# Last attention of a four-layer kernel: element passes over whole pairs of heads, the correction split by columns, value products of four heads together

**Trace summary.** One profiled execution on the slowest core, in us unless ns is written; L12 is line 12 of the kernel. 1 busy time (PEld: TensorE's weight loads), 2 busy tenths in 40 slices (PEclk: granted clock), 3 DMA queues, 4 the chain that ended last, 5 costly groups with the idle time before them and its releaser, 6 DMA issues. The chain is left out here.

```text
span 719.9 us, 13692 instructions; the slowest of 8 cores (707.5 to 719.9 us)
## 1 busy us (share of the span) xinstructions
PE 613.4 (85%) x5368; PEld 424.5 (59%) x5368; DVE 449.5 (62%) x1056; ACT 294.3 (41%) x614; POOL 224.5 (31%) x198
## 2 busy tenths in 40 slices
PE   3899999979688898898949896789897779889887
PEld 2676767648566777687915555645454434445444
DVE  5786758726714524352877754568555498898965
ACT  1276566612235353521123232223224467667631
POOL 2323071001101111120133340033324468797550
PEclk9899999968878999998979999779998879999999
DMA  6800000001000000000000000000000333333101
GB/s 179 272 4 2 2 2 2 2 0 46 1 2 1 3 1 2 2 2 1 1 0 1 2 0 1 0 2 0 1 0 23 115 94 111 94 115 97 59 1 30
DMA packets 16223, 22.88 MB, mean 32 GB/s; under 512 B 1776, under 2 KB 12400, under 8 KB 16032
## 3 DMA queue, kind: packets, MB, share of 16 engines
q1 hardware_dynamic: 14320, 21.09, 9.6%
q10 hardware_dynamic: 1840, 0.92, 0.4%
HBM read 18.33 MB, written 3.67 MB: 31 GB/s over the span
## 5 line engine op out<-in xcount | busy, mean ns | idle before, releaser
L2442 POOL TENSOR_TENSOR att_w_fix<-att_miss,att_w 128x512 f32<-128x512 f32 x48 | 65.8, 1384 | 27.3 <-DVE att_w L2399 27.3
L1708 ACT ACTIVATE att_prob<-bank,att_low 128x256 f32<-128x256 f32 x128 | 50.1, 474 | 14.7 <-DVE att_low L1558 11.8
L1558 DVE TENSOR_REDUCE att_low<-bank 128x4 f32<-128x1024 f32 x32 | 39.1, 1223 | 23.8 <-PE bank L1797 23.8
L2118 PE MATMUL bank<-att_q_rows,att_k_rows 72*128 72x256 bf16 x256 | 39.1, 284 | 15.1 <-DVE att_miss L2388 8.3
L2721 POOL TENSOR_TENSOR att_moved<-att_masked,att_low 128x392 f32<-128x392 f32 x16 | 13.5, 841 | 105.9 <-DVE att_low L2652 105.9
L2118 PEld LDWEIGHTS bank<-att_q_rows,att_k_rows 72*128 72x128 bf16 x256 | 22.1, 100 | 37.0 <-issue 15.7
L2874 PE MATMUL bank<-fold_vo,att_aT 128*128 128x128 f32 x256 | 35.2, 305 | 7.6 <-issue 4.4
L1791 PE MATMUL bank<-att_k,att_q_heads 64*64 64x256 f32 x512 | 40.2, 389 | 1.4 <-DVE att_q_steps L1516 0.7
L2085 ACT ACTIVATE att_inv<-bank 128x512 f32<-128x512 f32 x64 | 34.8, 597 | 12.5 <-PE bank L2118 12.5
L2874 PEld LDWEIGHTS bank<-fold_vo,att_aT 128*128 128x128 f32 x256 | 34.0, 218 | 9.6 <-issue 8.3
L2256 ACT ACTIVATE att_th<-bank 128x512 f32<-128x512 f32 x24 | 14.3, 596 | 59.8 <-PE bank L2327 53.0
(11 more groups left out here) (414 smaller groups left out, 1425.4 us busy)
## 6 DMA issues: line engine op xcount, KB each, us to landing
att_q_rows<-parts_dram SPq DMA_DIRECT2D x48, 96.0 KB
att_k_rows<-parts_dram SPq DMA_DIRECT2D x48, 96.0 KB
parts_dram<-att_parts SPq DMA_DIRECT2D x7, 384.0 KB, 2.5
wqkv<-in_L_attn_w_qkv_dram SPq DMA_DIRECT2D x1, 1536.0 KB, 10.9
const<-in_const_dram SPq DMA_DIRECT2D x1, 588.0 KB, 5.7
wd<-in_L_ffn_Wd_dram SPq DMA_DIRECT2D x1, 576.0 KB, 8.9
ffn_raw_int<-in_ffn_w_dram SPq DMA_DIRECT2D x1, 576.0 KB, 4.3
x_all<-in_L_attn_x_dram ACTq DMA_DIRECT2D x2, 256.0 KB, 4.6
```

The lines of the kernel that those rows point to most:

```text
L1558: dve.tensor_reduce(low[:, u % 2, :], unit_b[u % 2].rearrange("p half two c -> p (half two) c"), AX.X, ALU.max, negate=True).then_inc(low_ ...
L1708: last = act.activation(prob[:, u % 2, two, half, :], unit_b[u % 2][:, half, two, :], ACT.Exp, bias=low[:, u % 2, 2 * half + two:2 * half ...
L2118: last = pe.matmul(banks[e][:, j * S:(j + 1) * S], k_rows[:, kind, 2 * p + e, j * P:(j + 1) * P], q_rows[:, kind, 2 * p + e, :], start=Tru ...
L2442: pool.tensor_tensor(flat(w_fix[:, place % 4]), miss[:, n % 4, :], flat(w[:, n % 6]), ALU.mult).then_inc(w_pool.sem, 1)
```

**Starting point.**

| | before |
|---|---|
| median of 3 runs | 721.77 us (715.82 to 722.22) |
| the profiled execution's own time | 721.77 us |
| its span (slowest core) | 719.9 us |
| spans of the 8 cores | 707.5 to 719.9 us |
| TensorE, VectorE, ScalarE, GpSimd busy in the span | 613.4, 449.5, 294.3, 224.5 us |
| the same from 590 to 690 us, most of this attention's loop | 90.1, 89.9, 67.9, 78.1 us |
| granted clock of TensorE in the five fifths of it | 1.00, 0.91, 0.91, 1.00, 1.00 |

**Task.**

```
q, k = elu(q) + 1, elu(k) + 1                       # per head: 256 tokens x 8
num  = einsum('bhid,bhjd->bhij', rope(q), rope(k))  # 256 x 256
den  = einsum('bhid,bhjd->bhij', q, k)              # 256 x 256
out  = einsum('bhij,bhjd->bhid', num / den, v)      # then @ w_out + b_out
```

**Patch.**

- A pair's denominators lie in two adjacent banks, and so do its numerators. The logarithm, the exponential, `miss` and `w` are each one instruction over 1,024 columns for both heads, instead of two over 512. All heads have the same scaling.
- The correction is split by columns: GpSimd makes `w_fix` for the first 768 columns of every pair, VectorE corrects the last 256 in place, after the next pair's `miss`.
- The value products come for four heads at once: at even pairs the first terms (8 products), at odd pairs the second terms (6 products), one group of 32 columns after the other.
- `inv` and `miss` hold three pairs (before: two), `w` four (before: three). `th` and `hid` of the feed-forward ahead use the memory of `miss` and `w`.

```diff
-                act.activation(inv[:, n % 4, :], den_b[n % DEN][:, :], ACT.Ln).then_inc(logged.sem, 1)
-            for e in range(2):
-                n = t * HEADS + 2 * p + e
-                act.wait_ge(logged.sem, n + 1)
-                act.activation(inv[:, n % 4, :], inv[:, n % 4, :], ACT.Exp, scale=-1.0).then_inc(inverted.sem, 1)
+            n = t * PAIRS + p
+            if n >= 3:
+                act.wait_ge(roughed.sem, n - 2)
+            act.activation(inv[:, n % 3, :], den_b[n % 2], ACT.Ln).then_inc(logged.sem, 1)
+            act.wait_ge(logged.sem, n + 1)
+            act.activation(inv[:, n % 3, :], inv[:, n % 3, :], ACT.Exp, scale=-1.0).then_inc(inverted.sem, 1)
...
             if n >= 2:
-                pe.wait_ge(missed.sem, 2 * (n - 1))
-            products(pe, t, p, 0, [den_b[(2 * n + e) % DEN] for e in range(2)], den_ps)
+                pe.wait_ge(missed.sem, n - 1)
+            products(pe, t, p, 0, den_b[n % 2], den_ps)
...
+                def misses(n):
+                    dve.wait_ge(inverted.sem, n + 1)
+                    if n >= 3:
+                        dve.wait_ge(w_pool.sem, n - 2)
+                    dve.scalar_tensor_tensor(out=miss[:, n % 3, :], in0=den_b[n % 2], scalar=-0.5, in1=inv[:, n % 3, :],
+                                             op0=ALU.mult, op1=ALU.mult).then_inc(missed.sem, 1)
+
+                def weights(n):
+                    dve.wait_ge(num_ps.sem, n + 1)
+                    if n >= 4:
+                        dve.wait_ge(w_pool.sem, n - 3)
+                        dve.wait_ge(first_used.sem, (n - 4) // 2 + 1)
+                    dve.scalar_tensor_tensor(out=w[:, n % 4, :], in0=num_b, scalar=-2.0, in1=inv[:, n % 3, :],
+                                             op0=ALU.mult, op1=ALU.mult).then_inc(roughed.sem, 1)
+
+                def fixed(n):
+                    dve.wait_ge(roughed.sem, n + 1)
+                    dve.scalar_tensor_tensor(out=w[:, n % 4, POOLED:], in0=miss[:, n % 3, POOLED:], scalar=1.0, in1=w[:, n % 4, POOLED:],
+                                             op0=ALU.add, op1=ALU.mult).then_inc(w_dve.sem, 1)
+
                 def turn(t, nxt):
                     for p in range(PAIRS):
...
+                        n = t * PAIRS + p
+                        misses(n)
+                        if n >= 1:
+                            fixed(n - 1)
+                        weights(n)
...
-                            pool.tensor_tensor(flat(w_fix[:, place % 4]), miss[:, n % 4, :], flat(w[:, n % 6]), ALU.mult).then_inc(w_pool.sem, 1)
+                        n = t * PAIRS + p
+                        pool.wait_ge(roughed.sem, n + 1)
+                        if n >= 4:
+                            pool.wait_ge(second_used.sem, (n - 4) // 2 + 1)
+                        pool.tensor_tensor(w_fix[:, n % 4, :], miss[:, n % 3, 0:POOLED], w[:, n % 4, 0:POOLED], ALU.mult).then_inc(w_pool.sem, 1)
...
+                def first_terms(four):
+
+                    t, m = four // MEMBERS, four % MEMBERS
+                    pe.wait_ge(roughed.sem, 2 * four + 2)
...
+                    for j in range(N):
+                        for grp in (0, 2, 1, 3):
+                            pair, e = 2 * four + grp // 2, grp % 2
+                            if (j, grp) == (1, 1):
+                                pe.wait_ge(w_dve.sem, 2 * four + 2)
+                            last = value_product(t, m, grp, j, w[:, pair % 4, (2 * e + j) * S:(2 * e + j + 1) * S],
+                                                 start=(m == 0 and j == 0), stop=False)
+                    last.then_inc(first_used.sem, 1)
+
+                def second_terms(four):
+
+                    t, m = four // MEMBERS, four % MEMBERS
+                    pe.wait_ge(w_pool.sem, 2 * four + 2)
+                    for j in range(N):
+                        for grp in (0, 2, 1, 3):
+                            pair, e = 2 * four + grp // 2, grp % 2
+                            if (e, j) == (1, 1):
+                                continue
+                            last = value_product(t, m, grp, j, w_fix[:, pair % 4, (2 * e + j) * S:(2 * e + j + 1) * S],
+                                                 start=False, stop=(m == MEMBERS - 1 and j == 1 - e))
+                    last.then_inc(second_used.sem, 1)
...
                         numerators(t, p)
-                        if p >= 2:
-                            values(t, p - 2)
-                        elif t >= 1:
-                            values(t - 1, PAIRS - 2 + p)
+                        n = t * PAIRS + p
+                        if n >= 2 and p % 2 == 0:
+                            first_terms(n // 2 - 1)
+                        if n >= 3 and p % 2 == 1:
+                            second_terms(n // 2 - 1)
                         if p + 2 < PAIRS:
                             denominators(pe, t, p + 2)
```

More of the change, by code:

```diff
@@ L1926, in att3 @@
 def att3(nc, g, NB, pre, handed):
-    N, GROUPS, MEMBERS, PAIRS, DEN, PARTS = 2, 4, 4, HEADS // 2, 4, 3
+    N, GROUPS, MEMBERS, PAIRS, PARTS = 2, 4, 4, HEADS // 2, 3
+    POOLED = 3 * S
     ROWS9 = PARTS * PARTS * DK
@@ L1944, in att3 @@
         v = sb(pre + "v", [P, 2, N, HEADS * VCOL])
[L1945 to L1948, removed]
+        inv = sb(pre + "inv", [P, 3, 2 * N * S])
+        miss = sb(pre + "miss", [P, 3, 2 * N * S])
+        w = sb(pre + "w", [P, 4, 2 * N * S])
+        w_fix = sb(pre + "w_fix", [P, 4, POOLED])
         oT = sb(pre + "oT", [P, S])
@@ L1956, in att3 @@
         store = g["parts_dram"]
-        den_ps, num_ps, w_used, w_dve, w_pool = (Signal(nc, pre + n, PAIRS) for n in ("den_ps", "num_ps", "w_used", "w_dve", "w_pool"))
-        logged, inverted, missed, roughed = (Signal(nc, pre + n, HEADS) for n in ("logged", "inverted", "missed", "roughed"))
+        den_ps, num_ps, w_dve, w_pool = (Signal(nc, pre + n, PAIRS) for n in ("den_ps", "num_ps", "w_dve", "w_pool"))
+        logged, inverted, missed, roughed = (Signal(nc, pre + n, PAIRS) for n in ("logged", "inverted", "missed", "roughed"))
+        first_used, second_used = Signal(nc, pre + "first_used", MEMBERS), Signal(nc, pre + "second_used", MEMBERS)
         bank = g["bank"]
-        turned, o_b, den_b, num_b = bank[0], bank[1], bank[2:2 + DEN], bank[6:8]
+        turned, o_b = bank[0], bank[1]
+        den_b, num_b = [g["psum"][:, 1024 * (1 + n):1024 * (2 + n)] for n in range(2)], g["psum"][:, 1024 * 3:1024 * 4]
         out_b = turned[:, 0:N * P]
@@ L1972, in att3 @@
         LAST_R0, LAST_Q0, LAST_R1, LAST_Q1 = 8, 15, 20, 23
-        th = sb(pre + "th", [P, 2, 4 * P])
+        th = miss[:, 0, :].rearrange("p (b c) -> p b c", b=2)
         share = sb(pre + "share", [P, 2, 4 * P])
-        hid = sb(pre + "hid", [P, HID, 4 * P])
+        hid = w[:, 0:2, :].rearrange("p a (b c) -> p (a b) c", b=2)
         way = Route2(nc, g, sb, pre + "way_")
@@ L1984, in att3 @@
         gate_b, up_b, share_b = g["bank"][2:4], (g["bank"][5], g["bank"][4]), g["bank"][6:8]
[L1986 to L1998, removed]
         if ln["next"] is not None:
@@ L2040, in values_in @@
             if t >= 2:
-                dve.wait_ge(w_used.sem, w_used.at(t - 2, PAIRS))
+                dve.wait_ge(second_used.sem, second_used.at(t - 2, MEMBERS))
             for n in range(N):
@@ L2079, in inverses @@
             act.wait_ge(den_ps.sem, den_ps.at(t, p + 1))
-            for e in range(2):
-                n = t * HEADS + 2 * p + e
-                if n >= 4:
-                    act.wait_ge(roughed.sem, n - 3)
-                act.activation(inv[:, n % 4, :], den_b[n % DEN][:, :], ACT.Ln).then_inc(logged.sem, 1)
-            for e in range(2):
-                n = t * HEADS + 2 * p + e
-                act.wait_ge(logged.sem, n + 1)
-                act.activation(inv[:, n % 4, :], inv[:, n % 4, :], ACT.Exp, scale=-1.0).then_inc(inverted.sem, 1)
+            n = t * PAIRS + p
[4 more added lines that the diff above has]
+            act.activation(inv[:, n % 3, :], inv[:, n % 3, :], ACT.Exp, scale=-1.0).then_inc(inverted.sem, 1)
         def plain_in(act, half):
@@ L2113, in project_values, with products @@
             last.then_inc(s["v_ps"].sem, 1)
-        def products(pe, t, p, kind, banks, done):
+        def products(pe, t, p, kind, dst, done):
             for e in range(2):
                 for j in range(N):
-                    last = pe.matmul(banks[e][:, j * S:(j + 1) * S], k_rows[:, kind, 2 * p + e, j * P:(j + 1) * P],
+                    last = pe.matmul(dst[:, (2 * e + j) * S:(2 * e + j + 1) * S], k_rows[:, kind, 2 * p + e, j * P:(j + 1) * P],
                                      q_rows[:, kind, 2 * p + e, :], start=True, stop=True)
@@ L2425, in _ @@
                 each_turn(dve, NB, turn)
+                fixed(NB * PAIRS - 1)
                 add_out(NB - 1)
@@ L2480, in out_in @@
                 def out_in(t):
-                    act.wait_ge(w_used.sem, w_used.at(t, PAIRS))
```

(17 more changed lines are left out.)

**After the run.** Run time went up by 2.7%.

| | before | changed |
|---|---|---|
| median | 722.0 us (4 runs) | 738.09 us (4 runs, 737.01 to 740.17) |
| ratio | 1 | 1.0269, 95% interval 1.0229 to 1.0309 |
| the profiled execution's span (slowest core) | 719.9 us | 735.1 us |
| VectorE, TensorE busy from 590 to 690 us | 89.9, 90.1 us | 82.4, 76.6 us |
| the loop: first `miss` of the first pair to that of the last, mean of the 8 cores | 115.2 us | 131.6 us |

A forecast was written before the change was run, and what follows sets the result against it. The prediction took TensorE and VectorE together to bound the last attention. Its terms, -6 for wider passes, -4 for idle time and +0.5 for the drain, gave about -10: 711.5 us, 8 times in 10 between 701 and 723.

The forecast's parts named there:

- GpSimd's longer pass stays hidden: Last attention, GpSimd: 1.5 passes of 1.384 us a pair become one of about 2.0 us and stay hidden.
- The price of the correction, 0.42 us as half of the 844 ns before: VectorE's correction: from one of 844 ns per two pairs to one half as wide per pair, about 0.42 us each way.
- TensorE's value products halve, so that TensorE leaves the path: Last attention: 14 products take about 2 x 0.9 us per two pairs, not 3.7; TensorE's pair shrinks to about 2 us.
- VectorE gains up to 0.27 us a pair through wider passes: VectorE's passes: 2.45 us for 2.72 a pair, at most 8.8 us over 32 pairs, taken as 6 for overlap.
- 4 us of VectorE's idle time go: In the table's 100 us stretch, some 4 of VectorE's 10 idle us should go with TensorE's queue shorter.
- The drain grows by 0.5 us: End of the attention: about 0.5 us more, since the last pair is corrected in one piece.
- The way it could end slower: VectorE waits 0.4 us a pair for ScalarE's two whole-pair passes, 13 us in all, about 728 us; slower 0.17.

**Why the prediction was wrong.**

What was forecast was 711.5 us and faster; 738.1 was measured.

**The main cause.** The change puts VectorE's correction, a pass with two inputs in SBUF, behind the next pair's `miss`, where it meets GpSimd's pass over 768 columns of the same tiles. It then waits for the end of that pass: 1.13 us instead of 0.41, 27.5 us in all instead of the 13.5 us before. That closes a ring over VectorE and GpSimd of 3.31 us a pair in the stretches where nothing else is slower. With the pass replaced by one with a single SBUF input, at the same place and over the same columns, it took 0.41 us, a steady pair 2.59 us, and the kernel 729.8 us against 739.3 for the changed one on the same chip. Averaged over cores and runs that is 7.9 us of a loss of 19.3. The Trainium skill has this in "SBUF — State Buffer", section "Who interferes with whom": outside the modes that use two ports, a VectorE instruction with two SBUF inputs contends with a GpSimd instruction that reads SBUF, one with at most one such input does not. The trace agrees on both halves (1.13 and 0.41 us, and 1.21 us for `miss` and `w`, which read one input from PSUM, whatever GpSimd does).

**The second cause, nearly as large.** TensorE's clock. In the loop TensorE ran at the lower of its two levels (1.2 GHz) for 64.5 of 131.6 us, before for 18.7 of 115.2. At both ends of a sequence its products lie on the path: with the correction moved to right behind `w`, one such step took 3.50 us on the core that had the full clock and 5.8 to 5.9 on the seven that spent most of it at the lower level. Eight value products took 1.87 us at the lower level and 1.00 at the full one. With the correction moved and two products a pair added whose result nobody reads, 24 us of work in all, the time at the lower level fell from 62.9 to 26.8 us and the kernel from 732.8 to 725.6 us (ratios 1.0212 and 1.0075; 6.5 us for the mean core). So in that kernel less work for TensorE had cost time. In the changed kernel as it stands this is not shown: the same products added there took the time at the lower level from 64.5 to 40.0 us, but the kernel took 740.9 us, no less than without them. There TensorE's queue also waits for the late correction, and the added work stands behind that wait. The Trainium skill, "TensorE: Matmul & The Clock Gate", Part 1, says that this clock follows how busy the array has been of late; the runs agree (with the correction moved, TensorE was busy 77.0 us of 100 at a mean clock of 0.78; with the added products 88.6 at 0.91).

**The steps, one by one.**

- *GpSimd's longer pass stays hidden.* This is the step that failed. Its size was right, 1.83 us for the 2.0 forecast, and GpSimd was idle for much of the loop. But idle time on an engine was taken as freedom from it; the correction's price was taken at 0.42 us as if it ran alone, and it was 0.86 us on average (27.5 us for 32).
- *The price of the correction, 0.42 us as half of the 844 ns before.* The 844 ns was a mean that held waits already: on that core the 16 passes took from 0.68 to 1.47 us, and all 53 of 128 that took over 0.70 us, on all cores, ended 0.55 us after a GpSimd pass, mostly one of the preparations. The single durations would have shown the collision in the trace of the kernel before.
- *TensorE's value products halve, so that TensorE leaves the path.* The size was right: eight products in 1.0 us, where four took 0.90 before. The order in which the four heads come in the queue was not needed for it: with two heads by turns they also took 1.02 us, and four still started together. "Leaves the path, where the clock allows" missed that the relief itself takes the clock away.
- *VectorE gains up to 0.27 us a pair through wider passes.* Mis-sized. Durations of passes that follow each other overlap. Before, 512-column passes started every 0.60 us, for a duration of 0.68; the 1,024-column ones start every 1.13. That saves 4 x 0.60 - 2 x 1.13 = 0.14 us a pair. The correction of half the width each pair costs 0.46 (2.73 less 2.27, the pair without it) for the 0.30 of before, and takes it back: VectorE's own pace, in steps without a wait, is 2.73 us with the correction moved, and before it was 2.69, the mean of 2.39 and 2.99. So this term was nothing instead of -6; by the prediction's own words about half of 8.8 would have been 4.4.
- *4 us of VectorE's idle time go.* The reverse: in the same 100 us it was busy 82.4 us for 89.9, although its waiting for GpSimd (27.5 less 32 x 0.41, 14 us in the whole loop) counts as busy.
- *The drain grows by 0.5 us.* From the last pair's first `miss` to the end it grew by 2.2 us. With the correction moved it took 30.1 us on cores with 2.3 us of it at the lower clock and 33.6 on those with some 12, so that clock has a part in it.
- *The way it could end slower* was named as ScalarE's two whole-pair passes holding VectorE up, with 728 us (13 us on top of the forecast 711.5 would be 725). VectorE's idle time before `miss` that ended on ScalarE rose from 4.0 to 7.0 us only; the loss lay in other places.

**What stays open.** With the first cause mostly and the second largely gone the kernel was still 0.75% slower than before (interval 0.38 to 1.12%), its mean core 7.1 us, its loop 5 us longer: over a third of the loss. Of the loop's 5.1 us, 1.2 stand in the first three steps of the first sequence (5.24, 4.81 and 3.79 us against 4.75, 4.57 and 3.28) and 2.7 in the seven steps of the last. Without any correction on VectorE the first three were 4.78, 4.34 and 3.79, so that the correction makes up the excess of the first two. The excess of the third would fit hand-overs of whole pairs, but no run took these apart. What the added products themselves cost in that kernel was not measured either.

**What to carry to other kernels.**

Before VectorE gets a float32 pass with two SBUF inputs, look in the timeline at what GpSimd does at that moment: if it reads SBUF, price the pass to the end of GpSimd's, or order the two by a wait. Look at single durations where a group's mean is above what its width explains. Price passes by their start-to-start time and not by their duration. Taking work from TensorE where the path goes through short chains of it can cost the higher clock; look at the granted clock of that stretch after such a change, and try a few idle products before judging it. They help only where they do not stand behind a wait that the path goes through.

**What the runs showed of the hardware that was not expected.**

- A two-input VectorE pass that meets a running GpSimd pass ends 0.28 us after it (256 columns; so did all 159 that took over 0.5 us in the changed kernel, to 0.01 us), while alone it takes 0.41; one over 512 columns ends 0.55 us after it and takes 0.68 alone. The wait thus hides 0.13 us of the pass.
- At full clock eight value products of 32 columns, of four heads, need 1.0 us in either order; before, four of two heads needed 0.90 and two of one head 0.96. Their records start four, two and one at a time, every 216 to 240 ns.
- In the kernel with the correction moved, 24 us of TensorE work that computes nothing made it 7 us faster; in the changed kernel, where TensorE's queue waits for the late correction, the same work did not help (740.9 us).
